# Moving layer 1's edge-attribute loads from SP to ACT's queue in a four-layer graph network

## The edit

The loads of `a64` go from SP's function to ACT's. ACT issues the loads of the first two quads ahead of its loop. In step q it waits for the transposes of quad q, issues the four loads of quad q + 2 into the half that they leave, and then evicts the transposes. ACT also loads the row numbers into registers, once for each four quads. SP keeps the stores alone.

```diff
@@ edge_products, on SP
-                regs = [sp.alloc_register(f"erow_{k}") for k in range(RING)]
-
-                def top(item):
-                    sp.load(regs, row_row[0:1, bass.ds(item + LEAD, RING)])
 
                 def body(q, k, live):
-                    if live(0):
-                        if live(2):
-                            held(sp, ph["t_done"], q - 1)
-                        for j in range(4):
-                            r = sp.snap(regs[k % 4 * 4 + j], min_val=0, max_val=ROWS - 1)
-                            sp.dma_start(a64[:, k % 2 * 4 + j, :], e_a64[bass.ds(r * P, P), :]).then_inc(attr2[k % 2], 16)
                     if live(2):
                         held(sp, ph["e_ready"], q - 1)
                         sp.dma_start(e_pre[bass.ds(q - 2, 1), :, :, :].rearrange("o p j f -> p (o j f)"),
                                      E1[:, k % 2, :, :].rearrange("p j f -> p (j f)")).then_inc(e_out[k % 2], 16)
-                quad_steps(sp, 2, top, body, 4)
+                quad_steps(sp, 2, lambda item: None, body, 4)
...
@@ the layers' loop, on SP
-                    sp.wait_ge(a64_copied, 48 * (PIECES + 1))
                     edge_products()
...
@@ edges1, on ACT
                 ph = EDGE[1]
+                regs = [act.alloc_register(f"erow_{k}") for k in range(RING)]
+
+                def load(k, first):
+                    for j in range(4):
+                        r = act.snap(regs[first + j], min_val=0, max_val=ROWS - 1)
+                        act.dma_start(a64[:, k % 2 * 4 + j, :], e_a64[bass.ds(r * P, P), :]).then_inc(attr2[k % 2], 16)
+
+                def top(item):
+                    act.load(regs, row_row[0:1, bass.ds(item + (LEAD + 8), RING)])
+
+                act.wait_ge(a64_copied, 48 * (PIECES + 1))
+                act.load(regs, row_row[0:1, LEAD:LEAD + RING])
+                for k in range(2):
+                    load(k, 4 * k)
 
                 def body(q, k, live):
                     if live(0):
                         act.wait_ge(ph["t_done"], q + 1)
+                        if not isinstance(q, int) or q < QUADS:
+                            load(k, k % 4 * 4)
                         if live(2):
                             act.wait_ge(ph["e_done"], q - 1)
                         a.activation(eT1[:, k % 2, :, :].rearrange("p a b -> p (a b)"), bank[4][:, 0:256], ACT.Copy).then_inc(ph["ev_done"], 1)
...
-                quad_steps(act, 1, lambda item: None, body, 4)
+                quad_steps(act, 1, top, body, 4)
+                for k in range(2):
+                    act.wait_ge(attr2[k], 64 * (QUADS // 2 + 1))
                 barrier(act)
```

## What the kernel has to compute

```python
edge_index = jnp.stack([src, dst])
h = jnp.maximum(_layernorm(x, axis=-1), 0.0)
x = x + _L0_gnn_ref(h, edge_index, edge_weight, L0_gnn_W, L0_gnn_gamma, L0_gnn_beta, 6250, 6250)
...
# layer 1
messages = jax.nn.relu(x @ W_msg.T + b_msg)
aggregated = jax.ops.segment_sum(messages[src], dst, num_segments=x.shape[0])
updated = jax.nn.relu(aggregated @ W_upd.T + b_upd)
return updated + x
...
# layer 2: the part of e (edge_attr_64) in both products is what layer 1's stage prepares
msg_in = jnp.concatenate([h[src], h[dst], e], axis=-1)
messages = jax.nn.silu(msg_in @ w1 + b1) @ w2 + b2
gates = jax.nn.sigmoid(msg_in @ wg + bg)
```

## Baseline

| what | value |
|---|---|
| median of three runs | 5428.0 us |
| the profiled execution, its span | 5423.44 us, 5421.8 us |
| busy over the span | PE 76%, DVE 64%, ACT 36%, GpSimd 72% |
| gathers of layer 1, first and last start | 1867.5 and 2926.6 us |
| busy in 2300 to 2500 us (200 us of layer 1) | PE 132.71, DVE 70.32, ACT 52.63, GpSimd 152.45 us |
| granted TensorE clock in 2300 to 2500 us | 0.82 |

### One profiled run, no edit

How to read it: one execution, slowest core, us unless ns; L and a number is a source line. 1 busy time by engine, 2 the same in 40 slices (tenths; PEclk the granted TensorE clock), 3 DMA queues, 4 the chain that set the end, 5 groups by cost and what they waited for, 6 DMA issues and landing times. The chain is left out here.

```text
span 5421.8 us, 113728 instructions
## 1 busy us (share of the span) xinstructions
PE 4124.0 (76%) x21582; PEld 3111.5 (57%) x21583; DVE 3480.4 (64%) x11197; ACT 1925.5 (36%) x5540; POOL 3877.4 (72%) x3395
## 2 busy tenths in 40 slices
PE   0887888888884566666666888888888678777888
PEld 0666666666663344444444677777777555555556
DVE  4665565656553633333334788888887588888886
ACT  1322222222221222222222444434343455555554
POOL 2588888888885377777774477777777277777774
PEclk9655555555555787788778999999999788888888
DMA  5466566666666255555553466666665133333332
GB/s 158 87 90 93 89 93 89 92 92 90 92 89 125 68 180 182 183 177 179 179 182 113 150 192 191 188 192 189 190 189 175 39 56 56 56 56 56 56 56 59
DMA packets 822280, 660.18 MB, mean 122 GB/s; under 512 B 444330, under 2 KB 711252, under 8 KB 820827
## 3 DMA queue, kind: packets, MB, share of 16 engines
q0 software_dynamic: 214432, 287.62, 26.3%
q1 hardware_dynamic: 607674, 370.53, 25.0%
q10 hardware_dynamic: 96, 1.20, 0.1%
HBM read 464.78 MB, written 225.68 MB: 127 GB/s over the span
## 5 line engine op out<-in xcount | busy, mean ns | idle before, releaser
L670 POOL DMA_INDIRECT G<-table,src_it x2496 | 2516.0, 1008 | 897.4 <-issue 755.3
L642 POOL DMA_INDIRECT sums<-work,idx x832 | 1284.4, 1544 | 318.9 <-issue 173.2
L1388 DVE TENSOR_TENSOR big<-psum,big 128x129 f32 (+2 forms) x2496 | 825.2, 331 | 756.0 <-PE psum L766 527.8
L800 PE MATMUL psum<-work 128*128 128x128 f32 x1664 | 624.1, 477 | 197.0 <-DVE work L1435 172.7
L1037 ACT ACTIVATE work<-psum,work 128x128 f32<-128x128 f32 x832 | 305.8, 368 | 1065.6 <-PE psum L792 1064.7
L800 PEld LDWEIGHTS psum<-work 128*128 128x128 f32 x1664 | 409.1, 305 | 386.5 <-DVE work L1435 382.3
L887 PE MATMUL psum<-big,oh 128*128 128x256 f32 x1664 | 516.4, 465 | 139.8 <-DVE big L1572 101.0
L792 PE MATMUL psum<-big,work 128*128 x1664 | 580.0, 451 | 0.0
L766 PE MATMUL psum<-G,oh 128*128 128x129 f32 x1664 | 320.2, 352 | 337.3 <-DMA G<-table,src_it 321.9
L1427 DVE TENSOR_SCALAR work<-G,src_it 128x128 f32<-128x128 int32 x832 | 274.0, 329 | 384.6 <-PE psum L800 377.7
L766 PEld LDWEIGHTS psum<-G,oh 128*128 128x128 f32 x1664 | 275.8, 251 | 386.3 <-issue 361.6
(11 more groups left out here) (230 smaller groups left out, 6743.9 us busy)
## 6 DMA issues: line engine op xcount, KB each, us to landing
e_pre<-work SPq DMA_DIRECT2D x208, 512.0 KB
work<-e_pre SPq DMA_DIRECT2D x208, 512.0 KB
G<-e_src SPq DMA_DIRECT2D x832, 64.0 KB, 3.1
G<-table,src_it POOLq DMA_INDIRECT x2496
work<-e_a SPq DMA_DIRECT2D x832, 32.0 KB
e_a<-in_edge_attr_dram SPq DMA_DIRECT2D x51, 488.0 KB
sums<-work,idx POOLq DMA_INDIRECT x832
work<-e_a SPq DMA_DIRECT2D x832, 4.0 KB
```

The costliest lines, as they stand in the source:

```text
L642: pool.indirect_dma_start(sums[k % COPIES], bass.IndirectOffsetOnAxis(ap=idx[:, k:k + 1], axis=0), z_out[:, k, :], None, compute_op=ALU.ad ...
L670: pool.indirect_dma_start(G[:, k, 0:wid], None, tab, bass.IndirectOffsetOnAxis(ap=src_it[:, n:n + 1], axis=0)).then_inc(quad_in[k // 4], 16)
L800: t.matmul(bank[4 + s % 2][:, 0:P], same[:, s % 4, :], scaled[:, s % 4, :], start=True, stop=True).then_inc(ph["sum_done"], 1)
L1388: v.tensor_tensor(to, ps, to, ALU.add).then_inc(EDGE[layer]["acc_done"], 1)
```

## A guess before measuring

GpSimd's gathers, 5.09 us a quad, were taken to bound layer 1, with a TensorE and ACT loop of 4.98 us just below. Risks made 5.2 us likeliest: (5.2 - 5.09) x 208 = 23 us more, 5451 us, range 5418 to 5530.

## Timing with the edit

The kernel now needs 3.4% more time.

The changed kernel takes 5607.09 us, the median of eight runs (5603.09 to 5611.59), against 5423.74 us for the kernel before in eight runs: the ratio is 1.0337, 95% interval [1.0326, 1.0348], 183 us slower.

The account below looks back on a forecast made before the run.

Parts of the forecast that it names:

- GpSimd's gathers set the pace at 5.09 us a quad: Layer 1's edge stage: GpSimd issues gathers one after another, 944 ns each and about 0.30 us between, over 208 quads.
- taking the loads off SP frees nothing: Layer 1: the change touches neither GpSimd nor the gathers; any gain, from less disturbance of the gathers, was held small.
- the loop at 4.98 us: TensorE and ACT, per quad: transpose 0.44, handoff 0.12, issues 2.09, eviction 0.38, handoff 0.12, products 1.63, handoff perhaps 0.2.
- ACT's own total of 3.55 us: ACT's work per quad: issues 2.09, transposes' eviction 0.38 and the products' two evictions 1.08; claimed to stay under the period.
- the assumed second handoff of 0.2: End of the TensorE and ACT loop: a handoff ahead of the next transpose, perhaps 0.2 us, an estimate.
- a lower granted clock: TensorE: slower transposes and products, one of three risks said to push the mean quad over 5.09 us; no own size.
- below 5.09 us the loop costs nothing: Layer 1: if the loop stays under 5.09 us, GpSimd keeps the pace, 5428 us; within 0.2% had chance 0.36.
- a chance of 0.54: Whole kernel: the chance given to slower by over 0.2%; faster by over 0.2% had 0.10.
- register loads: ACT: a register load every fourth quad, one of three risks said to push the mean over 5.09 us; no own size.
- a dearer issue: ACT's queue: an issue dearer on ACT than on SP, a risk said to push the mean quad over 5.09 us.
- its dearest case, 5.5 us a quad: ACT's queue: an issue dearer by 0.13 us would make the quad 5.5 us and the time some 5515 us.

## Review

### Why the prediction was wrong

**What was right.** The prediction said that GpSimd's gathers set the pace at 5.09 us a quad, that taking the loads off SP frees nothing, and that the issues in front of ACT's eviction lengthen a loop between TensorE and ACT. These three held. With the loads left on ACT's queue but issued at the end of ACT's step, behind its evictions, the kernel took 5418.06 us, 0.9996 [0.9986, 1.0006] of the kernel before: no gain from freeing SP, and no cost from ACT's queue. The Trainium skill, "DMA: Bandwidth & Descriptors", section "Issuing engines are not separate DMA queues", says that DMAs from the scalar, sync and gpsimd engines all run on the same 16 DMA engines. That run fits this: its DMA share in 1900 to 2900 us was 0.59 at 180 GB/s, as in the kernel before, with an unchanged time.

**The main cause of the 183 us.** ACT's four issues, 1.88 us a quad, stand between TensorE's transposes and ACT's evictions, on which TensorE's next products wait. That makes a loop of 3.62 us on ACT's side (from the end of the transposes to the start of the next products), 1.74 us of products and 0.66 us of transposes: 6.02 us as a sum and 5.93 us as the measured period of a quad, longer than the 5.10 us that GpSimd needs. The aggregation sits in TensorE's order behind the loop's transposes, so GpSimd waits for it to free its ring (185 waits in the changed kernel). Moving only the issues behind the evictions gave all of it back.

**The step that failed.** The prediction closed the loop at 4.98 us, because it let TensorE's products wait for the eviction of the transposes alone. They also wait until ACT has evicted the products of the quad before (`e_ready`), as both use the same two PSUM banks, and in ACT's order those evictions stand behind the issues as well. In the changed kernel the transposes' and products' evictions together last 1.36 us (2257.96 to 2259.32), not 0.38 us. The prediction did name these 1.08 us, but only in ACT's own total of 3.55 us, which was under the period and bounded nothing. In 900 us of the stage TensorE waited 317.2 us for the products' evictions. With half of each products' eviction left out, the changed kernel fell from 5607.09 to 5478.55 us; with the issues between the transposes' eviction and the products' evictions it still took 5523.45 us. So these evictions are in the loop. From 4.98 to 6.02 us: ACT's side 3.62 instead of 2.71 (+0.91), transposes 0.66 instead of 0.44 (+0.22), products 1.74 instead of 1.63 (+0.11), the assumed second handoff of 0.2 absent (-0.20). The eviction term alone, +0.98 us (1.36 instead of 0.38), would have taken the prediction's loop to 5.96 us and its loss to (5.96 - 5.09) x 208 = 181 us. That this is so near the measured 183 us is chance: the issues were shorter than assumed and the second handoff absent, while the matmuls were longer, by about as much.

**The second term, mis-sized.** The matmuls were taken at the speed before. The prediction named a lower granted clock as a risk but gave it no term. The granted clock, a mean of stretches at 1.2 and at 2.4 GHz, was 0.66 in the stage instead of 0.80, with TensorE waiting for ACT in each quad, and products and transposes grew from 1.56 + 0.49 to 1.74 + 0.66 us. Both are in the loop, so that is 0.35 x 208 = 73 us of the 183 by this sum, an estimate, since no run held the clock still. The Trainium skill, "TensorE: Matmul & The Clock Gate", section "Part 1: The HAM clock gate (the "warmup" mystery)", says that the clock follows how busy TensorE has been recently. TensorE's matmuls in 1000 us fell from 3538 to 3026 together with the clock, which fits. Among the slowed kernels the two don't keep one order, though: 3344 matmuls at 0.68 with the halved evictions, and 3290 at 0.74 with three copies on ACT in the issues' place. The runs don't test the rule by itself.

**What was not the cause.** An issue was not dearer on ACT: four took 1.88 us, and 2.09 us on SP. Copies of ACT in the issues' place, with all loads left on SP, took the kernel to 5508.28 us (the evictions start 1.9 us after the first copy) and 5551.51 us (2.05 us). Of the changed kernel's remaining 55 us over the latter, its own durations account for 44: the loop is 0.21 us longer (0.09 on ACT's side, 0.12 in matmuls). Why the clock was 0.66 in one and 0.69 in the other, with ACT's side nearly equal, stays open, and so do the other 11 us.

**The threshold.** The prediction said that below 5.09 us the loop costs nothing. Two copies, 1.1 us in all, in the same place left the time at 5423.98 us, against 5422.98 us without them, so the threshold held. The forecast of a cost had the right direction, at a chance of 0.54, but its own loop, 4.98 us, was under the threshold, and it came to a cost only by risks put on top: register loads, a lower clock, a dearer issue. Of these the runs show the clock. The range ended at 5530 us because even its dearest case, 5.5 us a quad, left the products' evictions out.

### What to carry to other kernels

When work is put ahead of an instruction in an engine's order, list all that comes behind it, and for each later instruction on the other engines every semaphore it waits for: the loop closes through the last of them, here the buffer's release and not the data. Sum that loop and compare it with the pace-setter's period; an engine's own total (here 3.55 us of 5.09) says nothing on it. Put DMA issues whose data is needed only two steps later behind what another engine waits for, and add a margin for TensorE's clock to any loop that makes TensorE wait.

### What the runs showed of the hardware

- ACT's queue goes on to DMA issues while an activation runs. With the issues between the evictions, the first began at 2257.08 us, inside the eviction of 2256.93 to 2257.32 us. The order in the program is one of starts, so the same four issues cost 0.2 us less behind one eviction than ahead of it.
- In these single runs the cost of ACT's time was not proportional to its length: none for two copies (1.1 us), 88 us for three longer ones (1.9 us), 129 us with one small copy more. The small copy lengthened ACT's side by 0.14 us (3.39 to 3.53), 29 us over 208 quads, and the kernel took 43 us more. Products and transposes grew in the same step, from 2.14 to 2.28 us at a clock of 0.69 after 0.74. The two together come to 58 us by this sum, more than was measured: it is as rough as 10 us for each kernel.
